# Attention and MLP kernel on one core: stages two and three in pieces, stage three begun in stage two, weights loaded later

### Which function is being tuned?

```
q = layernorm(x);  k = v = ctx                        # 128 sequences of 64 rows, D = 128
q_prob, k_prob = prob(q), prob(k)                     # tanh * 0.499 + 0.5, row-normalised
log_ratio = log(q_prob) - log(k_prob)
sid = einsum('bnd,bmd->bnm', q_prob - k_prob, log_ratio)
attn_feat = softmax(-sid / sqrt(D)) @ v
f_diff = (v - attn_feat) @ W_diff.T + b_diff + q
h = layernorm(f_diff) * ln_g + ln_b
mlp = gelu(h @ W1.T + b1) @ W2.T + b2                 # 128 -> 512 -> 128
x = x + layernorm(mlp + f_diff) * ln_g + ln_b
out = x + quantize_e4m3(layernorm(x)) @ quantize_e4m3(Wf).T + bf
```

### What was edited?

Stages two and three go through 17 pieces, 15 of four tiles and two of two; a piece holds its number n, its first tile and its size g. The attention product uses three banks in turn, one for two tiles, and VectorE signals each two tiles of F. M1_B has three banks. The transposes, the high and low halves of pieces 0 and 1, and the first products and gelus of piece 0, are issued among the last steps of stage two. The last three pieces of stage three (n >= 14) are transposed by PE, the last two (n >= 15) get bf from a POOL add. The loads of W1 and W2 stand behind the first chunks, and two of three weight copies are VectorE's. The norm factors of F are computed by ScalarE for 10 pieces, by POOL for the rest.

```diff
+    pairs = pieces_of([G] * (NC - 1) + [2] * 2)
+    pieces = pieces_of([G] * (NC - 1) + [2] * 2)
+    NA, NP = len(pairs), len(pieces)
+    EARLY = 10
+    NORMS = NC - 2
+    BF_HERE = NP - 2
+    XQ_HERE = NP - 3
...
-    h_c = q_c
+    h_c = (E_c[:, C:2 * C], q_c[:, C:2 * C])
...
-        D_B, L_B, S_B, EP_B = bank[2], bank[3], (bank[4], bank[7]), ((bank[5], bank[6]), (bank[0], bank[1]))
-        M1_B, M2_B, HT_B, XQ_B, FF_B = (bank[0], bank[1]), (bank[2], bank[3]), bank[4], bank[5], bank[6]
+        D_B, L_B, S_B, EP_B = bank[2], bank[3], (bank[4], bank[7]), (bank[5], bank[6], bank[1])
+        M1_B, M2_B, HT_B, XQ_B, FF_B = (bank[2], bank[3], bank[7]), (bank[4], bank[1]), bank[0], bank[5], bank[6]
...
@@ SyncE, loads @@
-            for n in range(2):
-                load(Chunk(0, n, 0, NC))
+            for k in chunks[0:5]:
+                load(k)
             sp.dma_start(W1_raw.rearrange("p (j d) -> p j d", d=D),
                          W1.rearrange("(j p) d -> p j d", p=P)).then_inc(w_in, 16)
+            load(chunks[5])
             sp.dma_start(W2_raw, W2).then_inc(w_in, 16)
+            load(chunks[6])
...
@@ SyncE, stage three @@
-                if k.live:
+                if k.live and k.n < XQ_HERE:
                     sp.wait_ge(xq16_ready, k.n + 1)
                     wait(sp, ff_ps, k.n - 1)
                     sp.dma_start_transpose(tiles(buf(xqT_c, k)), buf(xq16_c, k)).then_inc(xqT_in[k.buf], 16)
...
@@ POOL, stage three, bf at lag 4 and the norm at lag 3 @@
+                if k.live and k.n < BF_HERE:
                     pool.wait_ge(xq_ready, k.n + 1)
+                    pool.dma_start(tiles(chunk(F, k)), over_tiles(bf_r, k.g), accum_op=ALU.add).then_inc(bf_added[k.n % 3], 16)
...
+                k3 = at(3)
+                if k3.live:
+                    pool.wait_ge(x1_var, k3.n + 1)
+                    wait(pool, xq_ready, k3.n - 1)
+                    pool.tensor_tensor(buf(xrstd, k3, G), buf(xvar, k3, G), pow_c[:, 0:k3.g], ALU.pow).then_inc(x1_rstd, 1)
+                if k.live and k.n >= BF_HERE:
+                    pool.wait_ge(xq_ready, k.n + 1)
+                    pool.tensor_tensor(tiles(chunk(F, k)), tiles(chunk(F, k)), over_tiles(bf_r, k.g),
+                                       ALU.add).then_inc(bf_done, 1)
...
@@ ScalarE, stage one @@
-                if is_chunk(k, 0):
-                    act.wait_ge(w_ps, 1)
+                if is_piece(k, W_AT + 2):
+                    act.wait_ge(w1u_sb, 1)
                     act.wait_ge(w_in, 16 * 5)
-                    act.activation(W1u, bank[3][:, :], ACT.Copy)
-                    act.activation(W1h[:, :], bank[3][:, :], ACT.Identity, scale=g_col[:, 0:1])
-                    act.activation(W2T[:, :], bank[4][:, :], ACT.Copy).then_inc(w_sb, 1)
+                    act.activation(W1h[:, :], W1u, ACT.Identity, scale=g_col[:, 0:1]).then_inc(w_sb, 1)
...
@@ ScalarE, stage two, behind the exponential (lag 2) @@
+                if is_piece(k, NA - 3):
+                    upper_half(pieces[0])
+                if is_piece(k, NA - 1):
                     act.preload_act_table_set("gelu_and_others")
+                    gelu(pieces[0], 0)
+                    gelu(pieces[0], 1)
+                    upper_half(pieces[1])
+                    squares(pairs[NA - 3])
+                    gelu(pieces[0], 2)
+                    squares(pairs[NA - 2])
+                    gelu(pieces[0], 3)
+                    squares(pairs[NA - 1])
...
@@ ScalarE, stage three, in front of the copy of the product with Wf @@
+                if q.live and q.n >= XQ_HERE:
+                    act.wait_ge(xqT_ps, q.n - XQ_HERE + 1)
+                    wait(act, ff_ps, q.n - 1)
+                    act.activation(buf(xqT_c, q), XQ_B[:, 0:q.g * D], ACT.Copy).then_inc(xqT_sb, 1)
...
@@ VectorE, stage one @@
+                if is_piece(r, W_AT):
+                    dve.wait_ge(w_ps, 1)
+                    dve.tensor_copy(W1u, bank[3][:, :]).then_inc(w1u_sb, 1)
+                if is_piece(r, W_AT + 1):
+                    dve.tensor_copy(W2T[:, :], bank[4][:, :]).then_inc(wt_sb, 1)
...
@@ VectorE, stage two, behind the add to F (lag 2) @@
-                if is_chunk(k, NC - 2):
+                        if i % 2 == 1:
+                            last.then_inc(f_half, 1)
+                if is_piece(k, NA - 5):
                     dve.wait_ge(frstd, 1)
-                    take_h(Chunk(0, 0, 0, NC))
+                    take_h(pieces[0])
+                if is_piece(k, NA - 3):
+                    lower_half(pieces[0])
+                    dve.wait_ge(dT_ps, NA - 1)
+                    take_h(pieces[1])
+                if is_piece(k, NA - 1):
+                    lower_half(pieces[1])
...
@@ TensorE, stage two: lag 2, then lag 1 @@
-                    wait(pe, f_ready, k.n - 1)
+                        if i % 2 == 0:
+                            wait(pe, f_half, (k.at + i) // 2 - 2)
...
+                if is_piece(k, NA - 3):
+                    turn_h(pieces[0])
+                if is_piece(k, NA - 1):
+                    mlp1(pieces[0], 2)
+                    turn_h(pieces[1])
                 k = at(1)
...
+                if is_piece(k, NA - 1):
+                    mlp1(pieces[0], 0)
+                    mlp1(pieces[0], 1)
...
@@ TensorE, stage three @@
-                        if is_chunk(m, 0) and j == 0:
-                            pe.wait_ge(f_ready, NC)
-                        wait(pe, gelu_ready, HB * m.n + (j - 1))
+                wait(pe, gelu_ready, HB * m.n + (j - 2))
...
+                if q.live and q.n >= XQ_HERE:
+                    pe.wait_ge(xq_ready, q.n + 1)
+                    wait(pe, xqT_sb, q.n - XQ_HERE)
+                    for i in range(q.g):
+                        last = pe.matmul(XQ_B[:, i * D:(i + 1) * D], tile(xq_c, q, i), ident8[:, :],
+                                         start=True, stop=True)
+                    last.then_inc(xqT_ps, 1)
```

More of the change, by code:

```diff
@@ L20, with __init__, pieces_of, is_piece @@
 E4M3_SAFE = 128.0
[L23 to L30, removed]
+class Piece:
+    def __init__(self, n, at, g):
+        self.n, self.at, self.g, self.buf, self.live = n, at, g, n % 2, True
+NO_PIECE = Piece(-1, 0, 0)
+NO_PIECE.live = False
+def pieces_of(sizes):
+    return [Piece(n, sum(sizes[:n]), g) for n, g in enumerate(sizes)]
 def wait(eng, sem, count):
-    if isinstance(count, int) and count <= 0:
+    if count <= 0:
         return
     eng.wait_ge(sem, count)
[L40 to L48, removed]
+def is_piece(k, n):
+    return k.live and k.n == n
+def run_steps(pieces, last_lag, step):
+    for n in range(len(pieces) + last_lag):
+        step(lambda lag, n=n: pieces[n - lag] if 0 <= n - lag < len(pieces) else NO_PIECE)
 def xattn_ffn_kernel(nc, x, ctx_in, W_diff, b_diff, ln_g, ln_b, W1, b1, W2, b2, Wf, bf, out):
@@ L282, in _ @@
                          allow_slow_non_contiguous=True).then_inc(w_in, 16)
-            for n in range(2, 4):
-                load(Chunk(n // 2, n % 2, 0, NC))
+            for k in chunks[7:]:
+                load(k)
             for row, vec in ((b2_r, b2), (g_r, ln_g), (bf_r, bf)):
                 sp.dma_start(row, vec.unsqueeze(0).broadcast_to([P, D])).then_inc(rows_in, 16)
-            for n in range(4, NC):
-                load(Chunk(n // 2, n % 2, 0, NC))
             sp.wait_ge(bd_hl_ready, 1)
@@ L300, in phase3 @@
                     sp.wait_ge(y_ready, k.n + 1)
-                    sp.dma_start(out_d[k.n], tiles(chunk(F, k))).then_inc(stored, 16)
-            run_steps(sp, NC, 6, phase3)
-            sp.wait_ge(stored, 16 * NC)
+                    sp.dma_start(out_d[:, k.at:k.at + k.g], tiles(chunk(F, k))).then_inc(stored, 16)
+            run_steps(pieces, 6, phase3)
+            sp.wait_ge(stored, 16 * NP)
         @block.gpsimd
@@ L340, in phase2, with add_b2 @@
                     wait(pool, dT_ps, k.n - 1)
-                    if is_chunk(k, EARLY):
+                    if is_piece(k, NORMS):
                         pool.wait_ge(norms, 2)
-                    for i in range(G):
-                        last = pool.tensor_scalar(tile(diff_c, k, i), all_tile(TK, k, i), per_tile(GAINK, k, i, 1),
-                                                  per_tile(SHIFT, k, i, 1), ALU.mult, ALU.add)
+                    for i in range(k.g):
+                        last = pool.tensor_scalar(tile(diff_c, k, i), all_tile(TK, k, i), per_tile(GAINK, k, i),
+                                                  per_tile(SHIFT, k, i), ALU.mult, ALU.add)
                     last.then_inc(kpart, 1)
             pool.wait_ge(norms, 1)
-            run_steps(pool, NC, 0, phase2)
+            run_steps(pairs, 0, phase2)
+            def add_b2(k):
+                pool.wait_ge(h_ready, k.n + 1)
+                pool.dma_start(tiles(chunk(F, k)), over_tiles(b2_r, k.g), accum_op=ALU.add).then_inc(b2_added[k.n % 3], 16)
+            pool.wait_ge(rows_ready, 1)
```

(154 more changed lines are left out.)

367 lines of the change are left out of this document (128 added, 239 removed).

### What did one profiled run look like?

How to read it: one execution, slowest core, us unless ns; L and a number is a source line. 1 busy time by engine, 2 the same in 40 slices (tenths; PEclk the granted TensorE clock), 3 DMA queues, 4 the chain that set the end, 5 groups by cost and what they waited for, 6 DMA issues and landing times.

```text
span 266.2 us, 5757 instructions
## 1 busy us (share of the span) xinstructions
PE 205.8 (77%) x1703; PEld 176.7 (66%) x1703; DVE 221.6 (83%) x860; ACT 203.0 (76%) x731; POOL 158.5 (60%) x203
## 2 busy tenths in 40 slices
PE   2568766654598778887599999999999999998101
PEld 1467554433486666665499999999999899997000
DVE  2789999998879999999623788999999999989952
ACT  4499999998669999997946667787787777776321
POOL 2375766666758566565173556666666777755550
PEclk9997799995569999999999999999999999999655
DMA  6955555530000000000066148799998888986898
GB/s 134 247 154 160 158 159 160 156 91 1 1 0 2 2 0 5 0 2 0 2 69 77 15 55 92 93 139 139 128 126 122 123 126 124 129 127 99 134 138 179
DMA packets 53472, 24.44 MB, mean 92 GB/s; under 512 B 10944, under 2 KB 53312, under 8 KB 53440
## 3 DMA queue, kind: packets, MB, share of 16 engines
q0 software_dynamic: 16896, 8.39, 29.9%
q1 hardware_dynamic: 36112, 15.48, 22.8%
q10 hardware_dynamic: 432, 0.20, 0.6%
HBM read 9.37 MB, written 4.19 MB: 51 GB/s over the span
## 4 chain that ended last, share of the span: by engine, by line
PE 45%; DVE 24%; ACT 19%; DMA 5%; issue 4%; POOL 2%; SPq 0%; DVEq 0%; POOLq 0%
PE bank L894 21%; ACT TQK L423 6%; ACT TQK L439 6%; DVE q_c L673 6%; DVE F L696 6%; DVE LN_c L681 6%; PE bank L884 6%; PE bank L885 5%; PE bank L886 5%; DMA LN_c<-in_ctx_dram 3%; ACT PV L434 3%; ACT vT_c L428 2%; PE bank L911 2%; DMA F<-rows 2%; PE bank L839 1%
## 5 line engine op out<-in xcount | busy, mean ns | idle before, releaser
L894 PE MATMUL bank<-W2T,TQK 128*128 128x128 f32 x512 | 67.5, 278 | 0.2 <-ACT TQK L515 0.2
L894 PEld LDWEIGHTS bank<-W2T,TQK 128*128 128x128 f32 x512 | 64.5, 191 | 4.6 <-issue 0.6
L515 ACT ACTIVATE TQK<-bank,b1c 128x512 f32<-128x512 f32 x64 | 43.8, 686 | 21.6 <-PE bank L886 21.5
L344 POOL TENSOR_SCALAR q_c<-TQK,GAINK,SHIFT 128x128 f32<-128x128 f32 x64 | 34.3, 549 | 18.7 <-PE bank L859 18.1
L326 POOL TENSOR_TENSOR xrstd<-xvar,pow_c 128x4 f32<-128x4 f32 x16 | 16.8, 1052 | 23.0 <-DVE xvar L601 23.0
L884 PE MATMUL bank<-hTh,W1h 128*128 128x512 f32 x64 | 29.1, 455 | 1.6 <-DVE hTl L769 1.6
L385 POOL TENSOR_TENSOR ovar<-sso,eps_c 128x4 f32<-128x4 f32 x16 | 3.1, 193 | 41.4 <-ACT TQK L529 41.4
L885 PE MATMUL bank<-hTl,W1h 128*128 128x512 f32 x64 | 25.4, 397 | 0.0
L886 PE MATMUL bank<-hTh,W1l 128*128 128x512 f32 x64 | 25.2, 394 | 0.0
L793 PE MATMUL bank<-ident,LN_c 128*128 128x128 f32 x64 | 12.6, 329 | 15.8 <-DMA LN_c<-in_ctx_dram 15.8
L839 PE MATMUL bank<-PV,E_c 64*64 64x129 f32 x256 | 18.5, 285 | 7.9 <-ACT E_c L474 7.9
(11 more groups left out here) (117 smaller groups left out, 621.1 us busy)
## 6 DMA issues: line engine op xcount, KB each, us to landing
F<-rows POOLq DMA_DIRECT2D x32, 256.0 KB, 4.9
LN_c<-in_ctx_dram SPq DMA_DIRECT2D x16, 256.0 KB, 3.1
X<-in_x_dram SPq DMA_DIRECT2D x16, 256.0 KB, 3.4
out_dram<-F SPq DMA_DIRECT2D x16, 256.0 KB, 5.0
LN_c<-in_L_xattn_W_dram SPq DMA_DIRECT2D x1, 256.0 KB, 6.5
lT_c<-in_L_xattn_W_dram SPq DMA_DIRECT2D x1, 256.0 KB, 4.8
LN_c<-LN_c SPq DMA_TRANSPOSE x16, 4.3
E_c<-in_L_xattn_W_diff_dram ACTq DMA_DIRECT2D x1, 64.0 KB, 3.1
```

The costliest lines, as they stand in the source:

```text
L344: last = pool.tensor_scalar(tile(diff_c, k, i), all_tile(TK, k, i), per_tile(GAINK, k, i, 1), per_tile(SHIFT, k, i, 1), ALU.mult, ALU.add)
L515: act.activation(buf(hid_c, m, HB * C)[:, j * C:(j + 1) * C], M1_B[j % 2][:, :], ACT.Gelu, bias=b1c[:, j:j + 1]).then_inc(gelu_ready, 1)
L894: last = pe.matmul(M2_B[m.buf][:, i * D:(i + 1) * D], buf(hid_c, m, HB * C)[:, j * C + i * D:j * C + (i + 1) * D], W2T[:, j * D:(j + 1) * ...
```

### What were the times without the change?

| | us |
|---|---|
| time, median of 3 | 268.82 |
| the profiled execution: time | 267.95 |
| the profiled execution: span of the trace | 266.2 |
| PE busy | 205.8 (77%) |
| DVE busy | 221.6 (83%) |
| ACT busy | 203.0 (76%) |
| POOL busy | 158.5 (60%) |

### Faster or slower?

New time over old: 0.9778, so faster.

| | before | after |
|---|---|---|
| time, median of 4 runs each, us | 268.84 | 263.01 |
| ratio, 95% interval | | 0.9778 [0.9761, 0.9795] |
| the profiled execution: time / span, us | 267.95 / 266.2 | 263.03 / 261.2 |
| PE busy | 205.8 (77%) | 210.6 (81%) |
| DVE busy | 221.6 (83%) | 223.6 (86%) |

A forecast was written before the change was run, and what follows sets the result against it. VectorE was taken to pace stage two and TensorE stage three; 268.8 less 3.7 (stage one and seam) and 8.1 (tail) gave 257.0, plus 1.0 for unforeseen stalls: 258.0 us, between 254.5 and 262.0.

The forecast's parts named there:

- The direction: Whole kernel: faster with chance 0.95, within 0.2% 0.02, slower 0.03.
- Stage one: Start of the kernel: two of three weight copies leave ScalarE, which carries the chain there, for VectorE; 1.0 us gained.
- The seam: Between stages two and three: piece 0's MLP ends at 134.5 instead of 138.17; 3.7 us gained, stage one included.
- The middle: Stage three from 166 to 238 us: the same products with TensorE at full load, so no gain.
- The tail: From 238.23, taken as the last product's end, to the span's end at 266.2: 28.0 us, net gain 8.1 us.
- the issue of piece 14's bf transfer: In the tail: the issue of piece 14's accumulating bias transfer moves from 253.74 to about 242 us.
- piece 14's transfer would hold VectorE up: In the tail: piece 14 still adds its bias by transfer, so VectorE's in-order queue waits for it.
- The forecast loss of 1.5 us: In front of the tail: half-size pieces leave VectorE as the limit for some 1.5 us.
- The way to end slower: Stage two: three attention banks instead of four cost about 0.9 us per step, 14 us in all, 271 us; slower 0.03.
- the pace of stage two: Stage two: the prediction said it runs at the pace of VectorE.

### Why was the prediction wrong?

The main cause of the measured outcome is two gains of about the same size. TensorE's unbroken stretch of MLPs runs 2.7 us earlier: the 15th of 16 chunks' MLP (that of piece 14, counted from 0) ends at 235.57 in place of 238.23 us. And the way from there to the end of the span, here called the tail, is 2.4 us shorter, 25.6 in place of 28.0 us. With the new end undone (full pieces, transfers for the transposes and for bf) and VectorE's old order put back, the kernel took 266.25 us beside 269.06 of before on the same chip; the whole change took 262.43 there.

**The direction** was right, the size was not: 258.0 us were forecast, in a range up to 262.0, and 263.0 came.

**Stage one, 1.0 us forecast for two weight copies leaving ScalarE.** The copies were worth that, and a second gain was put at nothing. Before, ScalarE made three copies without a pause from 16.14 to 17.67 us, and the two that left it took 0.48 us each. But the later loads of W1 and W2 also let the second chunk of ctx land earlier. First the row of the chain before, then that of the change:

```profile
1.78 7.67 DMA LN_c<-in_ctx_dram
```

```profile
1.78 6.48 DMA LN_c<-in_ctx_dram
```

It landed at 8.26 in place of 9.45 us (at 8.98 in a kernel with the loads where they stood before), and when the copies began before, ScalarE was already 0.8 us ahead in the change. Together the chain leaves its tanh 1.76 us earlier. The first transpose of stage two starts only 0.93 us earlier, as VectorE now centres b2 in front of it (three instructions from 65.70 us on), which stood at the seam of stages two and three before. That 0.93 comes so near to the forecast 1.0 is luck. With stage one as before the kernel took 264.34 us: 1.3 us more than the change by the medians, 0.7 by the ratios to before, which is within the noise.

**The seam, piece 0's MLP forecast to end at 134.5.** It ends at 135.23, 2.9 us earlier than before instead of 3.7. Stage two gives part of the lead back: the squares of its first chunk start 1.80 us earlier than before (VectorE waits 0.68 us for the first attention product where it waited 1.94), those of the 11th only 0.81 (112.97 in place of 113.78). The seam itself then brings 2.1 us. With piece 0's MLP moved back into stage three and behind all of F the kernel took 265.49 us, 2.5 more than the change (2.1 by the ratios), part of it a lower TensorE clock at the seam in the profiled execution.

**The middle, forecast to bring nothing.** Right within 0.3 us: the lead is 2.94 us at MLP 0 and 2.66 us at MLP 14, and TensorE is busy 69.60 of 69.60 us from 166 us on.

**The tail, 8.1 us forecast.** This is the step that failed. The prediction took 238.23 us for the end of the last product. It was the end of the 15th chunk's MLP; the 16th's ran on to 245.42, unseen in the chain of waits, because the chain passed over VectorE there. So of the 28.0 us that the prediction took for the way behind the last product a quarter was TensorE's work, and only 20.8 us lay behind it.

The term that carried the 8.1 us was the issue of piece 14's bf transfer, forecast to move from 253.74 to about 242 us; the prediction gives no working for it. It came at 251.44, only 2.3 us before its old place, which is no more than the lead that TensorE had. From the end of piece 14's own MLP to that issue it took 15.5 us before and 15.9 us after. The busy time in the two stretches shows why (stretch, length, busy TensorE, weight loads, VectorE, ScalarE, POOL, granted clock, DMA share, GB/s), first before, then the change:

```profile
238.23:253.74 15.51, 8.24 (x60) 6.70 (x57) 14.85 (x59) 8.30 (x26) 7.69 (x10) 0.83 0.79 125
```

```profile
235.57:251.44 15.87, 9.57 (x78) 8.28 (x75) 15.25 (x61) 8.94 (x31) 10.13 (x12) 0.93 0.83 129
```

VectorE is busy 14.85 of 15.51 us before and 15.25 of 15.87 us after. Its list, which the prediction did not price, stands in front of that issue, and the change took nothing out of it. What the tail gained came all behind the issue: from there to the end of the span it is 9.8 us in place of 12.5, where no second bf transfer follows and the last pieces are short.

**What the tail consists of now** is VectorE's list up to piece 14's bf issue, then that transfer, and then the last adds and stores. In a kernel that left three tiles of four out of the last add of pieces 10 to 13, and changed nothing else, two of these shortened adds stood in front of the issue, which came 0.8 us earlier. The tail fell from 25.6 to 24.2 us; the other 0.7 us of it were a quicker transfer, 4.64 us in place of 5.35, for which no run shows the cause. In the change VectorE waits 0.89 us for that transfer at 256.88, so the prediction was right that piece 14's transfer would hold VectorE up. In the chain of waits of that stretch GpSimd's power functions for the norm factors stand too (1.62 us at 247.61); no run changed them, so their share is open.

**How the parts of the new end work together** is seen in the stretch behind the 15th MLP:

| end of stage three | us |
|---|---|
| before | 28.0 |
| early start; full pieces, transfers, VectorE's old order in the last steps | 28.5 |
| the same, VectorE's new order | 30.5 |
| new order, short pieces, transfers | 29.3 |
| new order, full pieces, PE and POOL at the end | 27.7 |
| the change: new order, short pieces, PE and POOL | 25.6 |

The new order (output ahead of residual, quantising last) costs 2.0 us where the pieces are full. The short pieces bring 1.2 us alone and 2.1 with the short ways (PE for the transposes, a POOL add for bf), the short ways 2.8 alone and 3.7 with the short pieces. Short pieces by transfer shorten little, and a transfer of half the size is not much quicker: bf or b2 on 256 KB lands 4.9 us after its issue (median), on 128 KB after 4.6 in the change (two transfers) and after 4.1 in the kernel with short pieces and transfers (four). The Trainium skill ("DMA: Bandwidth & Descriptors", section on the anatomy of one DMA on the gpsimd path) gives for a transfer on that path about 2.0 us plus its bytes at 436 GB/s. By that page the estimate is 0.3 us saved by half the size, where the traces have 0.3 and 0.8; for 256 KB it is 2.6 us in all, and there the measured 4.9 decides.

**The forecast loss of 1.5 us from short pieces in front of the tail** was right in kind: TensorE needs 9.2 us, from 235.57 to 244.8, for the two short MLPs, where the full one took 245.42 - 238.23 = 7.2 us. Of the 2.0 us more about 0.8 are pauses: TensorE stands still for 0.96 us there, before for 0.18, and most of these pauses end with ScalarE or VectorE.

**The way to end slower, three attention banks stalling each step of stage two by 0.9 us,** did not happen in that size. The steps of stage two take 3.43 us at first, exactly as before (the squares on ScalarE start at 84.55, 87.97, 91.40 us; before at 82.91, 86.35, 89.77). From 98 us on three steps take 3.5 to 3.6 us and one, with the logarithms of the norm factors on ScalarE, 4.06; together they cost the 1.0 us of lead named above. No run shows whether the banks have a part in it. Nor is VectorE alone the pace of stage two, as the prediction had it: from 102 to 110 us before, VectorE is busy 7.93 and ScalarE 8.00 of 8 us.

What stays open: whether the change with VectorE's old order in its last steps would be faster still, and what the move of the norm factors from ScalarE to POOL is worth. Neither was tried.

### What carries over to other kernels?

Before a tail is priced, look up in the timeline of the busiest engine itself when it does its last work: the chain of waits leaves an engine where another one waits longer, and can pass over a whole piece of it. In a deep software pipeline the time behind the bottleneck's last piece is the other engines' backlog from all steps; add that up per engine first, and expect of shorter last pieces only what is left above that sum. A check for a forecast of this kind is one piece's own way: here piece 14 took 15.5 us from its MLP to its transfer's issue, and anything less had to name the work that leaves. Try shorter pieces, a shorter way and the order of the list in the drained steps together: here the kernels with only short pieces or only the short ways had tails of 29.3 and 27.7 us, against 28.0 before and 25.6 with both.

### What did the runs show of the hardware that was not expected?

The granted clock at the seam differs between executions of the same instruction lists. Full pieces in stage three leave everything up to piece 15 as in the change, and yet its profiled execution had the lower level (1.2 GHz) for most of 126 to 130 us, mean granted clock 0.59, where the change had 2.4 GHz. First the kernel with full pieces, then the change (clock third from last):

```profile
126.00:130.00 4.00, 4.00 (x26) 2.80 (x24) 0.83 (x4) 2.56 (x5) 3.51 (x6) 0.59 0.00 0
```

```profile
126.00:130.00 4.00, 4.00 (x34) 2.86 (x35) 1.80 (x7) 3.26 (x6) 3.67 (x6) 1.00 0.00 0
```

Its rows of the seam, then those of the change, start from nearly the same attention product and end 1.3 us apart:

```profile
121.50 1.10 PE bank L942 x16
...
131.80 1.79 PE bank L926 x16
134.28 2.25 PE bank L926 x16
```

```profile
121.69 1.10 PE bank L942 x16
...
130.50 1.79 PE bank L926 x16
...
132.98 2.25 PE bank L926 x16
```

Seven profiled executions have the same lists up to there. Four had 1.00 from 126 to 130 us and three 0.59 to 0.61. What TensorE did just before does not tell them apart: from 124 to 126 us it was busy 1.30 of 2 us in the kernel with full pieces, and 1.10 in the change, whose clock did not fall. A single profile's end of an MLP is therefore uncertain by over a microsecond, and the median and the tail had to carry the comparisons. The Trainium skill ("TensorE: Matmul & The Clock Gate", Part 1) says that when the array's clock changes varies from run to run for the same kernel, and the traces agree.
